# The scatters of a second edge sort dealt out anew over three stages of a graph, attention and experts kernel

## What was changed

Attention's end takes 5 rounds in place of 8, routing 4 in place of 14, and the experts 640 scatters in place of 432: six beside each of the first 106 tiles and two beside each of the last two. Beside the experts a new class feeds the two ring buffers by two small DMAs for each half, from HBM on the SP queue, in place of one load of all places and records ahead of the loop and the two copies on GpSimd.

```diff
+class FedScatter:
+    def __init__(self, nc, k, ph, order, start, count, HU):
+        self.rounds, self.tail = divmod(count, 2 * HU)
+        self.place = ph.sb("fed_place", [P, 2, HU], I32)
+        self.rec = ph.sb("fed_rec", [P, 2, HU, 4])
+        self.fed, self.turns = [ph.sem(f"fed{j}") for j in range(2)], ph.sem("fed_turns")
+        self.before = k.scattered_before
+        k.scattered_before += count // 2 * 16
+    def feed(self, sp, r, j, first=False, count=None):
+        HU = self.HU
+        count = HU if count is None else count
+        if not first:
+            sp.wait_ge(self.k.scattered[j], self.before + r * (16 * HU))
+        c0 = r * (2 * HU) + (self.start + j * count)
+        sp.dma_start(self.place[:, j, 0:count], self.order.places[:, bass.ds(c0, count)]).then_inc(self.fed[j], 16)
+        sp.dma_start(self.rec[:, j, 0:count], self.order.recs[:, bass.ds(c0, count), :]).then_inc(self.fed[j], 16)
+    def half(self, pool, r, j):
+        pool.wait_ge(self.fed[j], r * 32 + 32)
+        pool.sem_inc(self.turns)
+        for u in range(self.HU if not isinstance(r, int) else self.tail // 2):
+            self.nc.gpsimd.indirect_dma_start(
+                out=self.order.records[:, :], out_offset=bass.IndirectOffsetOnAxis(ap=self.place[:, j, u:u + 1], axis=0),
+                in_=self.rec[:, j, u, :], in_offset=None).then_inc(self.k.scattered[j], 16)
...
-def gat_layer(nc, k, X, src, dst, W_src, W_dst, att_src, att_dst, bias, gamma, beta, prelu, later, rounds=8):
+def gat_layer(nc, k, X, src, dst, W_src, W_dst, att_src, att_dst, bias, gamma, beta, prelu, later, rounds=5):
...
-            scatter = Scatter(nc, k, ps, later, 0, rounds)
+            scatter = Scatter(nc, k, ps, later, 0, rounds * 16)
...
-        scatter = Scatter(nc, k, ph, later, start)
+        scatter = FedScatter(nc, k, ph, later, start, EC - start, 6)
...
-                LEFT = scatter.ROUNDS - start
-                for j in range(2):
-                    gather(j, j)
-                    scatter.half(pool, start, j, True)
-                with pool.Fori(1, LEFT) as i:
+                LEFT = scatter.rounds
+                assert LEFT < R
+                with pool.Fori(0, LEFT) as i:
                     for j in range(2):
                         gather(2 * i + j, j)
-                        scatter.half(pool, i + start, j)
-                with pool.Fori(LEFT, R) as i:
+                        scatter.half(pool, i, j)
+                for i in range(LEFT, R):
                     for j in range(2):
                         gather(2 * i + j, j)
-                scatter.at = scatter.ROUNDS
+                        if i == LEFT and scatter.tail:
+                            scatter.half(pool, i, j)
...
             @block.sync
             def _(sp):
-                with sp.Fori(0, R) as i:
+                def store(t, j):
+                    sp.wait_ge(taken, t + 2)
+                    sp.dma_start(Y[bass.ds(t * P, P), :], Ys[:, j]).then_inc(sent[j], 16)
+
+                for j in range(2):
+                    scatter.feed(sp, 0, j, True)
+                with sp.Fori(0, scatter.rounds - 1) as i:
                     for j in range(2):
-                        sp.wait_ge(taken, 2 * i + j + 2)
-                        sp.dma_start(Y[bass.ds((2 * i + j) * P, P), :], Ys[:, j]).then_inc(sent[j], 16)
+                        scatter.feed(sp, i + 1, j)
+                        store(2 * i + j, j)
+                for i in range(scatter.rounds - 1, R):
+                    for j in range(2):
+                        if i == scatter.rounds - 1 and scatter.tail:
+                            scatter.feed(sp, i + 1, j, count=scatter.tail // 2)
+                        store(2 * i + j, j)
...
-def moe_layer(nc, k, X, Wr, br, ln_g, ln_b, W1, b1, W2, b2, later, start, rounds=14):
+def moe_layer(nc, k, X, Wr, br, ln_g, ln_b, W1, b1, W2, b2, later, start, rounds=4):
...
-            scatter = Scatter(nc, k, pb, later, start, rounds)
+            scatter = Scatter(nc, k, pb, later, start, rounds * 16)
```

More of the change, by code:

```diff
@@ L502, with __init__ @@
 class Scatter:
[L505 to L516, removed]
+    def __init__(self, nc, k, ph, order, start=0, count=EC, HU=8):
+        self.nc, self.k, self.order, self.start, self.HU = nc, k, order, start, HU
+        self.rounds, self.tail = divmod(count, 2 * HU)
+        assert self.tail % 2 == 0 and start + count <= EC
+        self.at, self.end, self.name = 0, start + count, f"{order.name}{start}"
+        cols = slice(start, self.end)
+        self.place = ph.sb(f"place{self.name}", [P, count], I32)
+        self.rec = ph.sb(f"rec{self.name}", [P, count, 4])
+        self.ring_place = ph.sb(f"ring_place{self.name}", [P, 2, HU], I32)
+        self.ring_rec = ph.sb(f"ring_rec{self.name}", [P, 2, HU, 4])
         self.ringed, self.turns = ph.sem(f"ringed{self.name}"), ph.sem(f"scatter_turns{self.name}")
         loaded = ph.sem(f"scatter_loaded{self.name}")
-        self.before = k.scattered_before - 16 * self.HU * start
+        self.before = k.scattered_before
+        k.scattered_before += count // 2 * 16
         with ph.block() as block:
@@ L527, in piece @@
     def piece(self, pool, rounds):
-        first, end = self.at, min(self.at + rounds, self.last)
+        first, end = self.at, min(self.at + rounds, self.rounds)
         def one(r, first=False):
@@ L533, in one @@
                 self.half(pool, r, j, first)
-        if first == self.start and end > first:
+        if first == 0 and end > first:
             one(first, True)
@@ L541, in piece, with half @@
         self.at = end
-    def half(self, pool, r, j, first=False):
+    def half(self, pool, r, j, first=False, count=None):
         nc, HU, sent = self.nc, self.HU, self.k.scattered
+        count = HU if count is None else count
         if not first:
             pool.wait_ge(sent[j], self.before + r * (16 * HU))
[L548 to L551, removed]
+        c0 = r * (2 * HU) + j * count
+        nc.gpsimd.tensor_copy(self.ring_place[:, j, 0:count], self.place[:, bass.ds(c0, count)]).then_inc(self.ringed, 1)
+        nc.gpsimd.tensor_copy(self.ring_rec[:, j, 0:count], self.rec[:, bass.ds(c0, count), :]).then_inc(self.ringed, 1)
+        pool.wait_ge(self.ringed, r * 4 + 2 * j + 2)
         pool.sem_inc(self.turns)
-        for u in range(HU):
+        for u in range(count):
             nc.gpsimd.indirect_dma_start(
@@ L558, in close @@
     def close(self, pool):
-        self.k.scattered_before = self.before + 16 * self.HU * self.at
+        assert self.at == self.rounds
+        for sent in self.k.scattered:
+            pool.wait_ge(sent, self.k.scattered_before)
+class FedScatter:
+    def __init__(self, nc, k, ph, order, start, count, HU):
+        self.nc, self.k, self.order, self.start, self.HU = nc, k, order, start, HU
+        self.rounds, self.tail = divmod(count, 2 * HU)
+        assert self.tail % 2 == 0 and start + count == EC
+        self.place = ph.sb("fed_place", [P, 2, HU], I32)
+        self.rec = ph.sb("fed_rec", [P, 2, HU, 4])
+        self.fed, self.turns = [ph.sem(f"fed{j}") for j in range(2)], ph.sem("fed_turns")
+        self.before = k.scattered_before
+        k.scattered_before += count // 2 * 16
+    def feed(self, sp, r, j, first=False, count=None):
+        HU = self.HU
+        count = HU if count is None else count
+        if not first:
[10 more added lines that the diff above has]
+                in_=self.rec[:, j, u, :], in_offset=None).then_inc(self.k.scattered[j], 16)
+    def close(self, pool):
         for sent in self.k.scattered:
@@ L1158, in _ @@
                 def _(pool):
-                    scatter.piece(pool, scatter.ROUNDS)
+                    scatter.piece(pool, scatter.rounds)
                     scatter.close(pool)
@@ L1173, in _ @@
                     scatter.close(pool)
-    return scatter.at
+    return scatter.end
 NE = 8
@@ L1656, in _ @@
                     scatter.close(pool)
-        moe_experts(nc, k, table, slots, tbk, tb_dram, ln_g, ln_b, W1, b1, W2, b2, Y, later, scatter.at)
+        moe_experts(nc, k, table, slots, tbk, tb_dram, ln_g, ln_b, W1, b1, W2, b2, Y, later, scatter.end)
         moe_combine(nc, k, X, Y, where, weight)
```

## The program it belongs to

```python
x = x + gat(layernorm(x), edge_weight1, ..., edge_index)
# mixture of experts: each node goes to its two best of 8 experts
probs = softmax(xt @ Wr + br)
top_p, top_idx = top_k(probs, 2)
h = gelu(einsum('end,edh->enh', xe, W1) + b1[:, None, :])
y = einsum('enh,ehd->end', h, W2) + b2[:, None, :]
out = (weights[:, :, None] * sel).sum(axis=1)
...
# message passing, by rows = src
msg = H[cols] * vals[:, None]
Hn = segment_sum(msg, rows, num_segments=N)
```

## The kernel as it stood

| | us |
|---|---|
| median of 3 runs | 21443.61 (21435.93 to 21449.04) |
| profiled execution, own time | 21427.66 |
| its span in the profile | 21425.9 |
| GpSimd busy in the span | 6033.6 (28%) |
| TensorE matmul busy | 14188.0 (66%) |
| VectorE busy | 11134.5 (52%) |

### Profiler output for the unedited kernel

The page is one execution under the profiler, slowest core; times in us unless marked ns, Lnnn a source line. Parts: engine busy times, 40 slices in busy tenths (PEclk is TensorE's granted clock), DMA queues, the critical chain, the costliest instruction groups (busy, mean ns, idle before and its releaser), DMA issues. The chain is left out here.

```text
span 21425.9 us, 696512 instructions
## 1 busy us (share of the span) xinstructions
PE 14188.0 (66%) x249848; PEld 10794.4 (50%) x249849; DVE 11134.5 (52%) x57848; ACT 7413.2 (35%) x56381; POOL 6033.6 (28%) x6537
## 2 busy tenths in 40 slices
PE   5416778822883565665777777777777777777776
PEld 3211236621452444444566666666666666666665
DVE  6325666641125545445455555555555555555555
ACT  0007841100110020010255555555555555555554
POOL 1676666675705747657100000000000000000000
PEclk9858987756996777777755555555555555555555
DMA  0000012301003333333100000000000000000000
GB/s 29 16 5 5 1 39 82 81 12 48 23 25 98 103 75 102 89 88 102 32 4 4 4 4 4 4 4 4 4 4 4 4 4 4 4 4 4 4 4 15
DMA packets 344107, 610.30 MB, mean 28 GB/s; under 512 B 152419, under 2 KB 222154, under 8 KB 340328
## 3 DMA queue, kind: packets, MB, share of 16 engines
q0 software_dynamic: 251520, 473.04, 8.8%
q1 hardware_dynamic: 89704, 98.43, 1.4%
HBM read 506.71 MB, written 64.29 MB: 27 GB/s over the span
## 5 line engine op out<-in xcount | busy, mean ns | idle before, releaser
L2024 PE MATMUL lr_Z<-ls_h,ls_V 128*128 128x1 f16 x225000 | 7182.9, 166 | 2968.8 <-DVE ls_h L2072 2828.3
L2024 PEld LDWEIGHTS lr_Z<-ls_h,ls_V 128*128 128x128 f16 x225000 | 6670.4, 105 | 3969.6 <-DVE ls_h L2072 3825.8
L2066 DVE SCALAR_TENSOR_TENSOR ls_c<-ls_S,ls_hc 128x1 f32<-128x1 f32 x12500 | 2371.0, 219 | 3616.6 <-ACT ls_S L2042 3616.6
L2041 ACT ACTIVATE ls_S<-lr_Z 128x1 f32<-128x1 f32 x12500 | 2068.8, 171 | 5248.9 <-PE lr_Z L2024 5248.9
L1985 POOL COPY ls_HT<-ls_h 128x250 f32 x50 | 19.8, 395 | 10760.5 <-DVE ls_h L2074 10760.5
L620 PE MATMUL prop_sum<-prop_G,prop_S 128*128 128x256 f32 x5040 | 1903.9, 557 | 1668.5 <-DMA prop_G<-hop_table,prop_idx 1267.3
L607 POOL DMA_INDIRECT prop_G<-hop_table,prop_idx x2520 | 2388.0, 948 | 1353.1 <-issue 807.2
L620 PEld LDWEIGHTS prop_sum<-prop_G,prop_S 128*128 128x128 f32 x5040 | 1432.1, 292 | 2140.2 <-issue 955.0
L2072 DVE TENSOR_TENSOR ls_h<-ls_S,ls_th 128x1 f16<-128x1 f32 x12500 | 1892.1, 162 | 800.6 <-ACT ls_th L2049 9.9
L2049 ACT ACTIVATE ls_th<-ls_c 128x1 f32<-128x1 f32 x12500 | 2095.6, 198 | 0.0
L2046 ACT ACTIVATE ls_S<-lr_Z 128x1 f32<-128x1 f32 x12500 | 2068.7, 171 | 0.0
(11 more groups left out here) (407 smaller groups left out, 14492.9 us busy)
## 6 DMA issues: line engine op xcount, KB each, us to landing
prop_G<-hop_table,prop_idx POOLq DMA_INDIRECT x2520
hop_table<-gnn_H SPq DMA_DIRECT2D x3, 6400.0 KB, 20.3
me_W<-in_L_ffn_W SPq DMA_DIRECT2D x16, 1024.0 KB, 10.8
moe_out<-me_Ys SPq DMA_DIRECT2D x108, 128.0 KB, 1.7
gm_AG<-gat_atable,gm_idx POOLq DMA_INDIRECT x840
gs_G<-gat_table,gs_idx POOLq DMA_INDIRECT x840
sd_records<-sc_ring_recsd,sc_ring_placesd POOLq DMA_INDIRECT x784, 2.1
ss_records<-me_ring_recss,me_ring_placess POOLq DMA_INDIRECT x432, 2.1
```

What stands on the lines that cost most here:

```text
L2024: mm = nc.tensor.matmul(Z[hf][bank][:, col:col + 1], (V2 if part == "21" else V1)[:, q, ROWS.index(row), :], hx[:, prev, q:q + 1], start=F ...
L2041: nc.scalar.activation(S[:, s % 2, m:m + 1], Z[hf][m][:, col:col + 1], ACT.Sigmoid, scale=back)
L2066: nc.vector.scalar_tensor_tensor(c[:, e, m:m + 1], S[:, e, KD + m:KD + m + 1], S[:, e, m:m + 1], hc[:, m:m + 1], ALU.mult, ALU.add).then_i ...
```

## Expected

The prediction took GpSimd's scatters to be what attention's end, routing and the experts' tiles with scatters waited for. Terms 66 + 79 + 104 + 5 = 254 us less gave 21190 us, range 21160 to 21240.

## Timing with the edit

New time over old: 0.9872, so faster.

The kernel after takes 21169.88 us (median of 4 runs, 21166.15 to 21173.58) against 21444.75 us before (21435.93 to 21449.04): 274.9 us less, ratio 0.9872 with a 95% interval of 0.9855 to 0.9889.

What follows compares the result with a forecast made beforehand.

Steps and rivals of the forecast that it cites:

- Attention's end: Attention's end: the phase waits for GpSimd and ends six halves of 11.1 us earlier, GpSimd still last; about 66 us less.
- Routing: Routing: with 64 scatters for 224, GpSimd is done near 4695 and the table's store ends the phase; about 79 us less.
- The load ahead of the experts: Ahead of the experts: the load of all left scatters falls away, an estimated 5 us less.
- The experts: Experts: all 108 tiles at TensorE's 10.2 us, 54 times 2.06 less what filling the pipeline hides; about 104 us less.
- The rival: Experts: feeds fail to hide, 5 us on top of 9 per half, time near 21580 us; chance of slower 0.015.

## Looking back

### Why the prediction was right

The main cause: GpSimd issued the 784 scatters at places where something waited for it, and now 704 of them go where nothing does. Three waits for it were shortened or ended: 64.1 us at attention's end, 90.9 us in routing and 111.6 us beside the experts, together 266.6 of the 274.9 us measured; 5.5 us more came from the load that was dropped ahead of the experts. The forecast of 254 us less was 21 us short, 12 of them in routing and 8 beside the experts.

- **Attention's end, forecast 66 us, measured 64.1.** The reasoning, that the stage ends with GpSimd and is shortened by six halves of about 11 us, held: GpSimd's own part went from 261.5 to 193.9 us. With the three rounds moved back here out of routing the stage grew by 62.9 us and the kernel by 66.3. That 64.1 lies so near the forecast is in part chance: of the 67.6 us that GpSimd saved, 5.2 were lost again, since from its last scatter to the next load took 8.7 us in place of 3.5, and 1.7 were won, since that load, now smaller, was over in 2.9 us in place of 4.6. VectorE's long operations are part of why GpSimd is late: a scatter that starts within one of them lasts about 13.2 us in place of 0.96, until 0.8 us after the operation's end, as these lines of the timeline after show:

```profile
4426.25 13.49 DVE L1173 TENSOR_TENSOR gf_XL<-gf_XL,gf_vec 128x12800 f32<-128x12800 f32 x1
4427.38 13.20 POOL L554 DMA_INDIRECT ss_records<-sc_ring_recss,sc_ring_placess  x1 [0.31 <-issue]
4439.78 13.49 DVE L1175 SCALAR_TENSOR_TENSOR gat_acc<-gf_XL,gf_vec 128x12800 f32<-128x12800 f32 x1
4440.88 13.22 POOL L554 DMA_INDIRECT ss_records<-sc_ring_recss,sc_ring_placess  x1 [0.30 <-issue]
```

  The Trainium skill, "SBUF — State Buffer", section "Who interferes with whom", says that a VectorE operation with two SBUF inputs contends with a GpSimd instruction that reads SBUF, and that the port pair they share is an exclusive lock. The trace agrees: one scatter gets through for each operation of 13.49 us. Which part of a scatter waits, the trace does not tell.

- **Routing, forecast 79 us, measured 90.9.** The mechanism was right: the stage ended with GpSimd's last scatter and now ends with the landing of the table. With fourteen rounds put back routing took 323.1 us again, as before. The term was mis-sized. The forecast compared the start of the last scatter with the landing of the store as timed before; from the stage's start to the end of the one is 311.3 us and to the landing of the other 229.4 us, 81.9 us less (the store landed in 20.3 us after, in 22.3 before). The other 9.0 us lie behind that: after GpSimd's last scatter the sort's first DMA starts 12.0 us later, after the table's landing 3.0 us later. They are the time of the DRAIN on GpSimd's queue that closes its block, to which the forecast gave nothing. Rows by line, of routing's last line (ns min/median/max, first and last start), before and then after:

```profile
L1229 POOLq DRAIN  x1: 15959/15959/15959, 4908.5 to 4908.5; - x1
L1229 SPq EVENT_SEMAPHORE  x1: 17/17/17, 4924.6 to 4924.6; - x1
```

```profile
L1267 POOLq DRAIN  x1: 12377/12377/12377, 4633.0 to 4633.0; - x1
```

  Before, the drain ended at 4924.5, 9.2 us after the end of the last scatter, and the other queues went on 0.1 us later. After, it ended at 4645.4, far ahead of the table's landing. In the other two kernels with 224 scatters here it again outlasted the last scatter by 9.2 us. Why it takes that long stays open.

- **The load ahead of the experts, forecast an estimated 5 us, measured 5.5** for the whole stretch from the sort to the first gather; the prediction names no row for its estimate. The load is where the 5.5 us were: before, it was issued 6.6 us ahead of the first gather, and after, the first feed 1.0 us ahead (timeline, before and then after):

```profile
5202.56 0.35 SPq L523 DMA_DIRECT2D me_placess<-ss_places  x1
...
5209.14 0.97 POOL L1466 DMA_INDIRECT me_XG<-moe_table,me_idx  x1 [118.46 <-ACT me_idx L1437]
```

```profile
5058.94 0.36 SPq L585 DMA_DIRECT2D me_fed_place<-ss_places  x1
...
5059.97 0.97 POOL L1504 DMA_INDIRECT me_XG<-moe_table,me_idx  x1 [112.29 <-ACT me_idx L1475]
```

  With the load kept and six a tile the stretch was 281.1 us long, against 281.9 before; in the four kernels with the feed it was 276.4 to 278.7.

- **The experts, forecast 104 us, measured 111.6.** That all tiles would go at TensorE's 10.2 us, because GpSimd's turn falls under it, held: both halves of the stage now run at 10.2 us and clock 1.00. The 54 tiles at 2.06 us are 111 us; the forecast took 7 us off that, as hidden in the pipeline, and the traces show no such loss: from the first store to the last is 108.1 us shorter, and from the first gather to the first store 3.5 us. With eight fed scatters beside 80 tiles, and the other stages as in the kernel after, the tiles with scatters took 11.4 us and the experts 96.4 us more.

The rival was that the feed's latency would come in series with GpSimd's turn, 5 us on top of 9, and make the kernel slower. It did not happen. GpSimd does wait for its feed, up to 2.9 us at a time (63.8 us over 49 tiles, 1.3 us a tile), but 1.3 us is what its turn of about 8.9 us leaves of a tile of 10.2. With eight fed scatters the turn is 11.40 us, the sum of nine DMAs of about 1.27, and the waits for the feed come to 6.5 us over the whole stage, so the feed hides where GpSimd has no time to spare. Nor is the feed the source of the gain: with six a tile over 72 tiles, the ring copies and the load kept, the experts took 1110.9 us, against 1111.9 with the feed. What the feed does change is space: 640 places and records are 640 x 20 = 12800 bytes a partition by the code, two fed halves of six 240. Whether all 640 could go beside the experts with that load was not tried.

TensorE's clock is an effect here and not a cause. At 11.40 us a tile, with TensorE waiting for gathers, the granted clock was 0.95, between the levels of 1.2 and 2.4 GHz as a mean of the stretch; before, at 12.26 us, it was 0.93; at six a tile, ring or feed, it was 1.00, all at 2.4 GHz. TensorE's busy time for a tile was longer at the lower clock (10.1 us at 0.93, 9.8 at 0.95, 9.1 at 1.00), but it stayed under the tile's time, and it was GpSimd's turn that equalled the tile both times.

### What to carry to other kernels

Background work on an engine costs nothing only while its turn is shorter than that of the engine that paces the loop: compare the two per iteration, and spread the work evenly over all iterations rather than packing the first half (six scatters a tile cost nothing here, eight cost 1.2 us on each tile). In a stage that ends with a barrier, find who arrives last, and give background work only up to the second to arrive: the same 48 scatters cost 63 to 66 us in one stage and nothing in the next. When sizing such a term, read on from the engine's last instruction to the first of the next stage: a drain that closes the block, here up to 9.2 us past GpSimd's last scatter, belongs to that engine's part.

### What was not expected of the hardware

GpSimd's DRAIN at the end of a block outlasts its last scatter by very different times, and the next stage waits for it when GpSimd is last. Behind routing the sort's first operation on VectorE came 1.5 us after the table's landing, but 10.6 us after the end of GpSimd's last scatter, 9.2 of them in the drain, though a scatter there lands in 2.1 us. Behind attention's end, where GpSimd was last in all kernels, the next load came 3.5 to 3.9 us after the last scatter with eight rounds and 8.7 us with five, and again the drain makes the difference (rows by line, before and then after):

```profile
L1108 POOLq DRAIN  x1: 8596/8596/8596, 4589.1 to 4589.1; - x1
```

```profile
L1146 POOLq DRAIN  x1: 13357/13357/13357, 4533.0 to 4533.0; - x1
```

It ended about 1.9 us after the last scatter before and 6.6 us after it after. The time does not follow the number of scatters in the block: 1.8 us with 16, 5.2 with 64, 6.6 with 80, 1.9 with 128 and 9.2 with 224, and much the same in every kernel with the same number. What the drain waits for stays open.

The profiled executions also differed by up to 21 us in the time at which they reached attention's end (4334.4 to 4355.6), with no change ahead of it, so a difference of spans alone would have misjudged this change by 17 us.
